# Quartering the diagonal blocks of groups 1 and 6 and reordering the last triangle of a symmetric similarity kernel

## What was changed

The blocks (1,1) and (6,6) join the quartered ones, so they also join the turned ones: a layer has 34 turned blocks instead of 32, 6 quartered instead of 4. The last triangle is now (6,6), (7,6), (7,7) instead of (7,6), (6,6), (7,7). Its blocks are turned with a lag of one step instead of two. On SyncE's queue five turned blocks instead of four stand ahead of the move of the last keys.

```diff
@@ blocks_in_order
-        if g:
+        if 0 < g < GROUPS - COLUMNS:
             inner.sort(key=lambda block: block[0] == block[1])
             order += inner + [(a, q) for a in range(g + COLUMNS, GROUPS) for q in own]
+        elif g:
+            order += inner
         else:
@@
-QUARTERED = [step for step, (a, g) in enumerate(BLOCKS) if a == g and COLUMNS <= g < GROUPS - COLUMNS]
+QUARTERED = [step for step, (a, g) in enumerate(BLOCKS) if a == g and 0 < g < GROUPS - 1]
@@
-TURN_LAG, FIRST_TURN_LAG = 2, 3
+TURN_LAG, FIRST_TURN_LAG, LAST_TURN_LAG = 2, 3, 1
 FIRST_COLUMN = CHUNKS
-QUADS_AHEAD_OF = (0, 2, 3, 4)
+LAST_TRIANGLE = 3
+QUADS_AHEAD_OF = (0, 2, 3, 5)
@@ turned_until
-    return [k for k in TURNED if k + (FIRST_TURN_LAG if k < FIRST_COLUMN else TURN_LAG) == step]
+    def lag(k):
+        if k < FIRST_COLUMN:
+            return FIRST_TURN_LAG
+        return LAST_TURN_LAG if k >= STEPS - LAST_TRIANGLE else TURN_LAG
+
+    return [k for k in TURNED if k + lag(k) == step]
@@ last_sums
-                    turned_step, step = STEPS - 1 - TURN_LAG, STEPS - 1
+                    turned_step, step = STEPS - 1 - LAST_TURN_LAG, STEPS - 1
```

## The computation

```python
def _L1_conv_ref(x, W):                      # _L2_conv_ref is the same with its own W
    t = jnp.einsum('bhwc,cd->bhwd', x, W).reshape(B, hw, C)
    xf = x.reshape(B, hw, C)
    inv_norm = jax.lax.rsqrt(jnp.maximum(jnp.sum(xf * xf, axis=-1, keepdims=True), EPS))
    xn = xf * inv_norm
    sim = jnp.einsum('bic,bjc->bij', xn, xn)          # 4096 x 4096, symmetric
    sim = jnp.power(jax.nn.relu(sim), GAMMA)          # GAMMA = 2
    y = jnp.einsum('bij,bjc->bic', sim, t)
    return y.reshape(B, H, Wd, C)
...
    x = x + _L0_conv_ref(_gn(x), L0_conv_kernel, L0_conv_bias)
    x = x + _L1_conv_ref(_gn(x), L1_conv_W)
    x = x + _L2_conv_ref(_gn(x), L2_conv_W)
    x = x + _L3_conv_ref(_gn(x), L3_conv_W_in, L3_conv_conv_w, L3_conv_conv_b, L3_conv_W_out)
```

## The kernel as it stood

| what | value |
|---|---|
| time, median of 3 runs | 415.8 us (414.77 to 416.24) |
| time of the profiled execution | 416.16 us |
| its span, slowest core | 414.4 us (412.2 to 414.4 over the cores) |
| PE (TensorE matmul) busy | 403.4 us, 97% |
| DVE (VectorE) busy | 362.7 us, 88% |
| ACT (ScalarE) busy | 293.3 us, 71% |
| DMA queue of SyncE | 62.0% of 16 engines' span |
| line 776, transposes, DVE | 236.0 us, x64; idle before them 17.5 us, of that 11.7 released by the DMA of turned_P |
| line 1072, similarities, PE | 228.6 us busy, x1152; idle before them 3.6 us |
| line 1114, direct products, PE | 130.3 us busy; idle before them 0.0 |
| line 1134, turned products, PE | 108.3 us busy; idle before them 0.7 us |
| DMA of turned_P, 256 KB / 64 KB pieces | 4.4 us / 2.2 us from issue to landing |
| chain that ended last | PE 79%, queue of SyncE 6%, DVE 5%, issue 4%, DMA 4%, ACT 2% |

### Its profile

How to read it: one execution, slowest core, us unless ns; L and a number is a source line. 1 busy time by engine, 2 the same in 40 slices (tenths; PEclk the granted TensorE clock), 3 DMA queues, 4 the chain that set the end, 5 groups by cost and what they waited for, 6 DMA issues and landing times.

```text
span 414.4 us, 6879 instructions; the slowest of 8 cores (412.2 to 414.4 us)
## 1 busy us (share of the span) xinstructions
PE 403.4 (97%) x2752; PEld 214.3 (52%) x2752; DVE 362.7 (88%) x304; ACT 293.3 (71%) x274; POOL 24.9 (6%) x35
## 2 busy tenths in 40 slices
PE   8899999999999999999998999999999999999996
PEld 8476443344445544455476443344445544455474
DVE  3677999699999999899777997799998999999776
ACT  1417999777768877688327999767768877688324
POOL 4200340000000000000000430000000000000000
PEclk9999999999999999999999999999999999999999
DMA  8500277887874798758600187897873788758701
GB/s 201 170 1 2 52 190 193 225 247 185 236 193 94 200 256 231 197 122 228 193 0 8 46 204 180 211 250 195 234 199 91 193 246 238 208 122 208 211 1 27
DMA packets 42048, 67.20 MB, mean 162 GB/s; under 512 B 5344, under 2 KB 11808, under 8 KB 42016
## 3 DMA queue, kind: packets, MB, share of 16 engines
q1 hardware_dynamic: 42016, 66.76, 62.0%
HBM read 3.83 MB, written 0.26 MB: 10 GB/s over the span
## 4 chain that ended last, share of the span: by engine, by line
PE 79%; SPq 6%; DVE 5%; issue 4%; DMA 4%; ACT 2%; POOL 1%; DVEq 0%; POOLq 0%
PE PS L1114 24%; PE PS L1072 23%; PE PS L1134 21%; SPq L446 3%; DMA placed<-in_placed_dram 2%; PE PS L952 2%; PE PS L916 2%; PE PS L993 1%; DVE X L797 1%; DMA turned_P<-Pq 1%; DVE Pq L776 1%; ACT R L570 1%; PE PS L1190 1%; ACT XS L558 1%; SPq L455 1%
## 5 line engine op out<-in xcount | busy, mean ns | idle before, releaser
L776 DVE STREAM_TRANSPOSE Pq<-P 128x2048 f32<-128x2048 f32 (+1 forms) x64 | 236.0, 3740 | 17.5 <-DMA turned_P<-Pq 11.7
L570 ACT ACTIVATE R<-PS 128x1024 f32<-128x1024 f32 (+1 forms) x144 | 137.0, 996 | 57.1 <-PE PS L1072 57.1
L1114 PE MATMUL PS<-P,TW 128*64 128x512 f32 (+1 forms) x560 | 130.3, 580 | 0.0
L580 ACT ACTIVATE P<-R 128x2048 f32<-128x2048 f32 (+1 forms) x68 | 126.7, 1863 | 2.2
L1072 PE MATMUL PS<-XS 128*64 128x512 f16 (+1 forms) x576 | 114.0, 374 | 3.6 <-ACT R L570 3.1
L1072 PE MATMUL PS<-XR,XS 128*64 128x512 f16 (+1 forms) x576 | 114.6, 373 | 0.0
L1134 PE MATMUL PS<-turned_P,TW 128*64 128x512 f32 (+1 forms) x464 | 108.3, 578 | 0.7 <-DVEq L804 0.4
L1114 PEld LDWEIGHTS PS<-P,TW 128*64 128x64 f32 x560 | 46.9, 137 | 65.8 <-issue 63.2
L797 DVE SCALAR_TENSOR_TENSOR X<-PS,y_unscale,X 64x512 f32<-64x512 f32 (+1 forms) x84 | 60.9, 726 | 7.9 <-PE PS L1134 3.2
L1072 PEld LDWEIGHTS PS<-XS 128*64 128x64 f16 x576 | 39.4, 110 | 41.3 <-issue 16.5
L1134 PEld LDWEIGHTS PS<-turned_P,TW 128*64 128x64 f32 x464 | 38.1, 137 | 39.7 <-issue 31.0
(11 more groups left out here) (107 smaller groups left out, 151.3 us busy)
## 6 DMA issues: line engine op xcount, KB each, us to landing
turned_P<-Pq SPq DMA_DIRECT2D x224, 256.0 KB, 4.4
turned_P<-Pq SPq DMA_DIRECT2D x32, 64.0 KB, 2.2
turned_P<-in_strips_dram SPq DMA_DIRECT2D x3, 512.0 KB, 11.7
XR<-XS SPq DMA_DIRECT2D x20, 64.0 KB, 2.0
X<-in_x_dram SPq DMA_DIRECT2D x4, 256.0 KB, 4.1
turned_P<-in_strips_dram SPq DMA_DIRECT2D x1, 640.0 KB, 8.9
XS<-XR SPq DMA_DIRECT2D x8, 64.0 KB, 3.8
out_dram<-X SPq DMA_DIRECT2D x4, 64.0 KB, 2.0
```

The source lines that it names most:

```text
L570: nc.scalar.activation(tiles_of(Rr[at % R_SLOTS], step, e), PS[:, bank:bank + 2, 0:cols].rearrange("p z (c n) -> p z c n", n=HALF_BANK), A ...
L580: nc.scalar.activation(Pp[at % P_SLOTS][:, cols], Rr[at % R_SLOTS][:, cols], ACT.Square).then_inc(sq_done, 1)
L776: nc.vector.transpose(Pq[n % Q_SLOTS][:, 0:squares].rearrange("p (b j k r) -> p k j b r", b=QUADS, j=tiles, k=tiles), Pp[at % P_SLOTS][:, ...
L1114: ins = mm(sums.rearrange("p (c n) -> p c n", n=HALF_BANK), TW[:, half, tile, :], tiles_of(Pp[at % P_SLOTS], step, jj // HALF_TILES)[:, jj ...
```

## On the chip

The edit cost 1.8% of the run time.

The change made the kernel slower: 423.1 us median of 7 runs against 415.8 us, ratio 1.018 (95% interval 1.016 to 1.020). The prediction was 414.1 us. One of the seven runs, at 492.0 us, had one die at a granted clock of 0.82; the ratio leaves it out, and the experiments' times leave such runs out too. The profiled execution has spans of 416.4 to 420.7 us over the cores, against 412.2 to 414.4 before: the loss differs between cores, and the slowest one sets the time.

The account below looks back on a forecast made before the run. TensorE was taken to bound both similarity layers. A net 0.43 us less a block, for two blocks in each of two layers, made 1.7 us less: 414.1 us forecast, range 413.1 to 415.5.

Parts of the forecast that it names:

- Quartering takes 0.43 us of TensorE's work a block: At each newly quartered diagonal block: 0.43 us less similarities, 0.43 less direct product, 0.43 more for the turned quarter.
- TensorE bounds both layers, so work taken from it comes off the end: Both similarity layers: TensorE is busy 97% of the span with nearly no idle time, so 1.7 us should come off.
- Four more small transposes meet VectorE where it has room: Near a layer's start VectorE waits for landed moves, so four more transposes of 1.18 us were expected to fit.
- The layer's end keeps some 2 us to spare: At a layer's end, (7,6) was to land near 393 us against TensorE's need near 395.2.
- The 6.8 us that it gave (7,6) before: Slack at the layer's end before the change: moves of (7,6) ended at 389.29, TensorE wanted it at 396.08.
- The strongest way to the other side: Late additions and moves make TensorE wait 1 to 2 us at each layer's end: about 417.5 us; chance of slower 0.09.

## Looking back

### Why the prediction was wrong

A turned block is one that VectorE transposes, four DMAs of SyncE's queue move, and TensorE then multiplies. (1,1) is the diagonal block of group 1, which the change quarters and so also turns; (3,0) is the turned block ahead of it, and (2,1) and (3,1) are the two behind.

**The main cause of the loss: time in SyncE's in-order queue of moves.** In the first blocks of a layer the trace of the kernel before already shows this queue full, on core 6 from 56 to 90 us without a gap of more than 0.2 us: besides four issues a turned block (3.4 us) it carries the moves of keys and queries between the halves (2 to 2.5 us a block of keys). (2,1) had its moves issued from 68.26 to 71.61, they had landed by 75.9, when VectorE's wait for them ended, and TensorE took the block at 76.83: under 1 us to spare. (3,1) had landed by 81.75 and was taken at 81.99. The change puts the four moves of (1,1) ahead of both. On the slowest core they took 2.7 us, TensorE was ready at 76.56 and got (2,1) at 78.66, and it waited 1.0 us more for (3,1). Over both layers TensorE waited 5.0 us a core instead of 0.06. With four moves of one 64-byte piece in that place of the unchanged kernel, which add hardly more than their issues of 0.6 us each, the kernel took 421.0 us against 415.6, and with four of 2 KB 421.5 us against 415.9; with four of 64 KB there it took 420.4, no more, and with the 64 KB moves issued by GpSimd instead 416.2 against 415.6. So the queue's time by itself makes some 5 of the 7 us, and the load of the moves under 1.

**Part of the loss comes behind a wait, from the clock.** After waits of about 2 us TensorE's granted clock was at half on some cores (1.2 GHz, not 2.4), and two products took 5.2 us instead of 3.4. In the profiled execution of the change that is 1.7 us on two of the eight cores; other waits of 2 us weren't followed by it. It isn't another cause, but it makes a late block dearer than its wait, and the slowest core sets the time.

Below, "first blocks" is the time from the direct product of a layer's block 0 to that of block 12, and "the rest" from there to the end of block 34's direct product, each as the median of the cores. The first blocks went from 58.9 to 61.3 us in layer 1 and from 59.0 to 62.8 in layer 2.

**Step by step:**

- Quartering takes 0.43 us of TensorE's work a block: right. With (6,6) quartered and the new last triangle alone, (1,1) left as it was, the rest of each layer went from 102.8 to 102.4 us, and the kernel from 415.9 to 415.6 us.
- TensorE bounds both layers, so work taken from it comes off the end: wrong in the first blocks of a layer. TensorE's wait was only 0.2 us before, but a small wait says that nothing is late yet, not how near the next resource is. With a second resource full and under 1 us of slack, TensorE's saving at (1,1) can't come off.
- Four more small transposes meet VectorE where it has room: this is the step that failed, and it failed by the row that it took for room. VectorE's waits for landed moves near the start of a layer, 2.3 and 1.8 us, weren't spare time to be filled; they were the sign that the moves set VectorE's pace there. A turned block was priced as a transpose of 1.2 us, and its four issues weren't priced at all. They cost some 2.6 us of a full queue, six times the 0.43 us that TensorE saves by (1,1).
- The layer's end keeps some 2 us to spare: nearly right in effect, wrong in size. TensorE waited for (7,6) 0.4 us or less on any core with the full change, and 0.3 us was lost between the layers. But the prediction took 4 to 5 us from the end of a transpose to the landing of its block, about the 4.4 us of one move, where four issues come one after another: on core 2 the transpose ended at 395.1, the issues ran from 395.2 to 398.5, the last move landed at 402.3, 7.2 us after the transpose, and TensorE took the block at 402.38. Nothing was to spare, by the same omission. The 6.8 us that it gave (7,6) before had it too: 389.29 is the end of the last issue, that move landed at 392.8, and TensorE wanted the block at 396.08, so 3.3 us were to spare.
- The strongest way to the other side named late moves, 1 to 2 us a layer, but at the layer's end; they came at its start and cost 2.3 and 3.8 us.

**The ring slot and the load weren't it.** With (1,1) in transpose and landing buffers of its own the kernel took 423.3 us, no better. Four added moves of 64 KB by GpSimd cost 0.15%, and on SyncE no more than four of 64 bytes.

**What stays open.** With the change's moves of (1,1) issued by GpSimd the kernel took 420.7 us, and with own buffers on top 419.9: 2 to 3 us came back and not 5 or more. The first blocks of layer 1 hardly gained (60.9 us with both, against 61.3 with the change and 58.9 before) while those of layer 2 did (59.6, against 62.8 and 59.0). Two things carry what is left. The four moves of the block ahead of (1,1) took 5.0 us to issue in the first layer instead of 3.6 (median of the cores with both changes), beside GpSimd's own issues, so that (2,1)'s still started about a microsecond late. TensorE hardly waited for (2,1) then, 0.24 us a core or less in a layer; it waited for (3,1), 1.0 to 1.2 us a core in the first layer and up to 2.7. The last move of (3,1) took up to 6.8 us from issue to landing in the kernels that turn (1,1), 6.3 us in the full change, never more than 4.8 us in the kernel before, and 5.1 us at most in those that only add moves. Why that one move lands late once (1,1) is turned wasn't shown. Neither the slot nor the load does it by itself. Some of the 7 us may be of this kind too: of the 5.0 us that TensorE waited a core in the full change, 3.4 were for (2,1) and 1.3 for (3,1). In the execution with GpSimd's moves alone, half clock behind the waits for (3,1) made the two slowest cores another 1.7 us slower.

The Trainium skill, page "Perfetto Trace Analysis", section "What "DMA-bound" means", lists as one of the bounds the sequencer that issues the DMAs, when its track is solid with them, and says that this window is the generation of descriptors and not the movement of data. This case's trace agrees: SyncE's rows stand end to end with the DMA engines 77 to 98% busy in stretches of 3 us from 54 to 96 us of the kernel before, and an issue took 0.6 us for 64 bytes and for 64 KB. That single issues of 256 KB moves took up to 2.1 us isn't explained by a run here. The Trainium skill, page "DMA: Bandwidth & Descriptors", section "Issuing engines are not separate DMA queues", says that issuing from several engines saves only sequencer time, "which is usually small relative to the DMA itself". The runs agree on what is saved, but it wasn't small here: it was 2.5 us a layer in a full queue and worth 1.2% of the kernel.

### What to carry to other kernels

Before work is traded from the busiest engine to a path through DMA, put together the timeline of the queue that issues it, in the stretch where the new work falls: rows that stand end to end mean that each further issue moves everything behind it, however little it carries. An engine's wait for landed data beside a busy engine isn't room; it names the resource that sets the pace of that stretch. Price a move split in four as four issues one after another and the landing of the last, and take the slack from one block at the stretch with the least of it, not from the share over the span. Where the engine that sets the pace must wait, look at its granted clock behind the wait as well: a wait of 2 us could cost 3.7.

### What the runs showed of the hardware that was not expected

- A move's issue on SyncE's queue took about 0.6 us (2.49 us for four, gaps included) for one piece of 64 bytes, and the same (2.54 us for four) for 128 pieces of 16 bytes and for 64 KB. Among the moves of 256 KB single issues took up to 2.1 us, with the same form.
- 256 KB of moves issued by GpSimd (2.35 us for four in GpSimd's track) in a stretch where SyncE's queue was full cost 0.15% of the kernel; four moves of 64 bytes on SyncE cost 1.2%.
- A delay at the start of a layer wasn't the same on all cores: TensorE's wait for moved blocks went from 3.4 to 7.3 us over the cores of one execution, and the span of the slowest core grew by 6.3 us where that of the median core grew by 5.0.
- Of the cores with waits of about 2 us some had TensorE's granted clock at 0.50 behind it and some not; where it was, two products took 5.2 us instead of 3.4. It shows in the kernel with four one-piece moves as well, behind a wait of 2.33 us on its slowest core: its first blocks took 4.2 us longer than before.
